# Crediting the 24 places of an output ring ahead of the row scatters instead of behind them, in a mixture-of-experts kernel

### Which function is being tuned?

```python
x = x + xattn(layernorm(x), ctx)                  # blockwise fp8-rounded product, per batch
h = layernorm(x)
scores = sigmoid(h @ gate_w.T)                    # 64 experts in 8 groups
topk_idx = top8(masked(scores + e_bias))          # best 4 groups, then best 8 experts of a token
w = scores[topk_idx] / sum * 2.5
for e in range(64):                               # 176 hidden units per expert
    y += (silu(h @ Wg[e].T) * (h @ Wu[e].T)) @ Wd[e].T * w[e]
out = x + y + shared_expert(h)                    # 352 hidden units
```

### What does the change do?

The one instruction that adds 24 to `y_home` moves in POOL's stream from behind the 64 row scatters to a place ahead of the waits that precede them. Nothing else changes; lines from L536 to L556 have a number higher by one afterwards.

```diff
@@ -533,6 +533,7 @@
                 pool.wait_ge(rank_st[k % 2], (k // 2 + 1) * C * 16)
                 pool.sem_inc(ranks_in, 1)
 
+            pool.sem_inc(y_home, YRING)
             pool.wait_ge(xf_ok, C)
             pool.wait_ge(cw_ok, 1)
             pool.wait_ge(dest_ok, 1)
@@ -554,7 +555,6 @@
                     out=ret, out_offset=bass.IndirectOffsetOnAxis(ap=idx[:, place:place + 1], axis=0),
                     in_=y[:, place, :], in_offset=None, bounds_check=ROWS - 1, oob_is_err=False).then_inc(y_out[r], 16)
 
-            pool.sem_inc(y_home, YRING)
             pool.wait_ge(filled, TOPK * 16)
             for r in range(R):
                 send_home(0, r, r)
```

### What did one profiled run look like?

How to read it: one execution, slowest core, us unless ns; L and a number is a source line. 1 busy time by engine, 2 the same in 40 slices (tenths; PEclk the granted TensorE clock), 3 DMA queues, 4 the chain that set the end, 5 groups by cost and what they waited for, 6 DMA issues and landing times.

```text
span 397.4 us, 8503 instructions
## 1 busy us (share of the span) xinstructions
PE 273.3 (69%) x1485; PEld 217.9 (55%) x1486; DVE 269.2 (68%) x732; ACT 170.4 (43%) x409; POOL 170.2 (43%) x194
## 2 busy tenths in 40 slices
PE   0003299778761000099999999997899999997791
PEld 0002174435660000088888888886678888886640
DVE  3899879946520000278888888886678888887676
ACT  1152344210231000056766676665566766675400
POOL 7034402267677777534443333343234333343200
PEclk9999999989967555589999999999999999999996
DMA  7992000025984333237456676777877485779955
GB/s 227 422 426 117 1 1 2 0 92 182 324 269 172 145 138 135 109 100 217 130 180 203 191 218 211 232 233 235 245 227 241 137 280 166 223 223 391 396 179 174
DMA packets 38412, 77.43 MB, mean 195 GB/s; under 512 B 6318, under 2 KB 23450, under 8 KB 36605
## 3 DMA queue, kind: packets, MB, share of 16 engines
q1 hardware_dynamic: 17308, 41.11, 31.0%
q10 hardware_dynamic: 12960, 16.23, 14.9%
q0 software_dynamic: 8128, 19.94, 13.4%
HBM read 47.71 MB, written 32.16 MB: 201 GB/s over the span
## 4 chain that ended last, share of the span: by engine, by line
PE 38%; issue 14%; DVE 11%; DMA 11%; POOL 9%; SPq 3%; DVEq 1%; ACT 1%; POOLq 0%; ACTq 0%
PE bank L1215 15%; PE bank L1254 14%; POOL xs L543 9%; PE bank L1240 4%; PE bank L1209 3%; DMA d_ring<-w_down 3%; DMA rows<-xs 3%; DMA xs<-xw,sidx 2%; DMA s_int<-ret 1%; DVE x L1033 1%; DVE gtop L846 1%; DVE x L1024 1%; SPq L400 1%; DMA early_c<-w_gu 1%; DVE gu_lo L348 1%
## 5 line engine op out<-in xcount | busy, mean ns | idle before, releaser
L553 POOL DMA_INDIRECT ret<-early,idx x84 | 81.5, 971 | 132.3 <-DVE early L1014 126.9
L1254 PE MATMUL bank<-d_ring,early_c 88*128 x336 | 89.6, 389 | 1.1 <-issue 0.7
L348 DVE TENSOR_TENSOR gu_lo<-early_c,gu_hi 128x704 fp32r<-128x704 f32 x87 | 76.8, 883 | 0.8 <-ACT gu_hi L344 0.6
L543 POOL DMA_INDIRECT xs<-xw,sidx x64 | 63.1, 985 | 27.4 <-issue 26.0
L1240 PE MATMUL bank<-ident,early_t 128*88 128x128 f32 x168 | 33.5, 281 | 53.8 <-DVE early_t L361 53.5
L344 ACT ACTIVATE gu_hi<-early_c 128x704 fp32r x87 | 68.0, 782 | 5.6 <-SPq L407 5.6
L670 ACT ACTIVATE early_c<-bank 88x256 f32<-88x256 f32 x84 | 32.1, 382 | 86.6 <-PE bank L1240 86.6
L1254 PEld LDWEIGHTS bank<-d_ring,early_c 88*128 88x128 f32 x336 | 58.5, 192 | 11.3 <-issue 5.0
L1215 PE MATMUL bank<-gu_hi,r_hi 128*128 128x352 f32 x170 | 62.5, 368 | 2.0 <-DVE r_lo L354 2.0
L1011 DVE SCALAR_TENSOR_TENSOR idx<-beyond,rows 128x1 int32 x84 | 13.2, 157 | 62.5 <-POOLq L557 49.9
L1215 PE MATMUL bank<-gu_hi,r_lo 128*128 128x352 f32 x170 | 55.5, 327 | 0.0
(11 more groups left out here) (231 smaller groups left out, 301.7 us busy)
## 6 DMA issues: line engine op xcount, KB each, us to landing
rows<-xs ACTq DMA_DIRECT2D x90, 176.0 KB
early_c<-w_gu SPq DMA_DIRECT2D x37, 352.0 KB
ret<-late SPq DMA_DIRECT2D x8, 1024.0 KB, 15.0
d_ring<-w_down SPq DMA_DIRECT2D x36, 176.0 KB
xc<-ret SPq DMA_DIRECT2D x2, 1024.0 KB, 7.2
s_int<-ret SPq DMA_DIRECT2D x2, 1024.0 KB, 9.4
ret<-early,idx POOLq DMA_INDIRECT x84
xc<-x SPq DMA_DIRECT2D x2, 512.0 KB, 4.2
```

The lines of the kernel that those rows point to most:

```text
L348: v.tensor_tensor(gu_lo[:, b:b + 1, :], gu_ring[:, bass.ds(nth % R, 1), :], gu_hi[:, b:b + 1, :].bitcast(fp32), ALU.subtract).then_inc(glo ...
L543: pool.indirect_dma_start(out=xs, out_offset=bass.IndirectOffsetOnAxis(ap=sidx[:, c, at:at + 1], axis=0), in_=xw[:, c, :], in_offset=None, ...
L553: pool.indirect_dma_start(out=ret, out_offset=bass.IndirectOffsetOnAxis(ap=idx[:, place:place + 1], axis=0), in_=y[:, place, :], in_offset ...
L1254: ins = pe.matmul(OB[b][:, 0:H], iT[:, b, s, :], d_ring[:, place, s, :], start=(s == 0), stop=(s == 1))
```

### How long did it take before?

| | us |
|---|---|
| median of 3 runs | 399.45 |
| lowest and highest of the 3 | 398.95, 399.61 |
| the profiled execution | 399.22 |
| its span | 397.4 |
| PE busy | 273.3 (69%) |
| DVE busy | 269.2 (68%) |
| ACT busy | 170.4 (43%) |
| POOL busy | 170.2 (43%) |

### What was predicted before the run?

One stall of about 50 us, DVE waiting for a credit behind POOL's scatters, was taken to bound the kernel. Sum: 399.2 - 47.2 (stall) + 0 (ring) + 0.5 (clock) + 0.7 (send lag) = 353.2 us, range 351 to 360.

### Faster or slower?

New time over old: 0.888, so faster.

| | before | after |
|---|---|---|
| median us | 399.2 (4 runs, 398.88 to 399.61) | 354.48 (4 runs, 353.74 to 355.48) |
| the profiled execution, us | 399.22 | 353.74 |
| its span, us | 397.4 | 351.5 |

The ratio is 0.888, 95% interval 0.886 to 0.891: faster, by 44.7 us. 353.2 was forecast, in a range of 351 to 360.

A forecast was written before the change was run, and what follows sets the result against it.

The forecast's parts named there:

- steps 1 and 2: Loop start: DVE resumes at 117.0, ACT waits 2.3 us for the fourth rank at 125.4; gain 47.2 us.
- step 1: Loop start: DVE goes on at 117.0, so ACT reaches the load of tile 8 at about 123.1 us.
- steps 3 and 4: Loop during and after the scatters: later ranks cause no further stop, and the ring of 24 outputs costs nothing.
- step 4: Ring at DVE's step 24: first send lands 2.6 us after starting, about 171; slack 5.7 us, cost 0, bound 2.4.
- step 5: TensorE's clock after PE's pause at 124 to 126 us: slower products cost 0.5 us, 1.3 at worst.
- step 6: POOL's 20 outputs to catch up from 166.6, level near 226; stretched weight transfers cost 0.7 us, at most 4.
- step 3: Loop behind the gate: later ranks come every 10.3 us, each 9 us or more ahead; no further stop.
- signs of being wrong: L534 wait at 136 or later; credit wait at step 24; POOL DMAs over 0.99 us; sends draining behind last tile.
- signs of being right: Among them: one ACT stop of 2 to 3 us, scatters ending near 167, sends at 1.3 to 1.7 us until 226.
- first rival: Late scatters and crowded DMAs: the forecast's mechanism at its upper bounds, 359.7 us; chance 0.17.
- POOL is shut out by DVE: Scatters beside the loop: every L348 (0.88 us per step) holds POOL off, giving 379 us; chance 0.03.
- Slower than before: Same lockout of POOL for longer than L348: at 45% of POOL's time, 402 us; chance 0.02.

The follow-up runs named there:

- the runs with 60 instructions: Kernel before plus 60 unused VectorE subtractions ahead of DVE's first step: two SBUF operands 404.1 us; second operand in PSUM 400.1 us; kernel before 397.2 in that job.

### Why was the prediction right?

**The stall (steps 1 and 2).** Right as a mechanism, and 1.1 us off in size. "This time is firm" was the step that failed: the fourth rank came at 126.5, not 125.4, since the scatters at 113.67 and 120.66 took 1.53 and 1.50 us. Each had started in an L348. The second is one that the running loop puts there and the standing one didn't. The first is not: it is the last L348 of the front part, which the kernel before has too, and there no scatter started in it.

```profile
113.67 1.53 POOL L544 DMA_INDIRECT xs<-xw,sidx  x1 [0.30 <-issue]
...
113.46 0.89 DVE L348 TENSOR_TENSOR gu_lo<-early_c,gu_hi 128x704 fp32r<-128x704 f32 x1 [0.64 <-ACT gu_hi L344]
```

```profile
111.66 0.89 DVE L348 TENSOR_TENSOR gu_lo<-early_c,gu_hi 128x704 fp32r<-128x704 f32 x1 [0.63 <-ACT gu_hi L344]
```

In this execution the front part came 1.9 us later (L361 at 118.53, 116.65 before), so that its last L348 met a scatter's start. That half of the delay looks like chance: in the five traces with an early credit the fourth rank came between 125.5 and 126.8. The late front part also made ACT reach the load of tile 8 some 1.7 us after step 1's 123.1; the gate hid it. The gain was 46.1 us instead of 47.2.

**Later ranks and the ring (steps 3 and 4).** Right that neither holds the loop up, with less to spare than I said. The ranks came every 11.4 us ((172.1 - 126.5) / 4) instead of 10.3. The first credit of a send (L565) came at 177.94, 4.9 us behind the start of the first send where step 4 had 2.6, and DVE's L1011 of step 24 at 180.55: 2.6 us of slack, not 5.7. I had named crowded transfers as the danger. The DMA share in 140:170 us was 0.77 to 0.84, under the 0.86 that I worked out, and POOL stood only 0.6 us for landings during all scatters. Of the 5.5 us by which the eighth rank was late, 4.4 lie in the starts of the scatters (the last at 168.35, 163.96 before), which the stretched DMAs explain (68.4 us busy instead of 63.1). The other 1.1 is the landing of the last scatter, 3.7 us instead of 2.6.

The waits do name a credit three times, at steps 23, 27 and 39, first at 23:

```profile
178.61 0.16 DVE L1011 SCALAR_TENSOR_TENSOR idx<-beyond,rows 128x1 int32 x1 [0.69 <-POOLq L565]
```

That step's credit is the 24th, which was there from the start; those of steps 27 and 39 had come 6.7 and 17.6 us earlier. Every fourth step stands some 0.6 us or more there, because DVE's sequencer loads its registers (L340); another step's credit came by chance in that gap.

**The clock (step 5).** Zero instead of 0.5: tile 3's down product, behind the gate, took 1.13 us, not the 1.79 of the earlier trace rows, and the granted clock of 123 to 131.8 us was 1.00, the 2.4 GHz level, after a mean of 0.67 in 114.2 to 123 us, in which PE was busy for 7.7 of 8.8 us. The clock did not fall in the pause.

**The lag of the sends (step 6).** POOL was level with DVE at 244 us, not at 226: its DMAs were longer, and each send waits for the fourth one before it. The stretch where weights limit cost 0.9 us more than before (tiles 40 to 52), and 0.7 were forecast. Its waits (L680 for L407) were 8.5 us, in 201:248, against 8.2.

**Not in the sum:** 1.5 us between tiles 8 and 20. In 136:170 us DVE's L1011 stood 3.3 us in four "issue" waits, against 2.4 in 182:215.5 before; that is 0.9 of the 1.5, and the rest I can't place. The waits also name a rank there once, for 0.5 us:

```profile
147.91 0.34 ACTq L637 DMA_DIRECT2D rows<-xs  x1
148.87 0.38 ACT L670 ACTIVATE early_c<-bank 88x256 f32<-88x256 f32 x1 [0.47 <-POOLq L534]
```

But the load ahead of that L670 was under way at 147.91, and the rank that came at 148.84 was not one it needed; the L670 of the next tile stands 0.46 us for PE. No rank held the loop again, as step 3 has it. The register loads ahead of L1011 took up to 0.93 us:

```profile
L340 DVEq TENSOR_LOAD <-quad_tab x10: 597/776/931, 137.9 to 225.8; - x10
```

Before, in the same steps (182:282 us), it was 595/599/608. Why they are longer is not settled; no run was made for it. Against that 1.2 us came back at the end, near the planes. So the forecast landed 0.5 us from the profiled execution by luck, with two errors that nearly cancel: the gate came 1.1 us later, and behind it the loop lost 0.2 us on balance instead of 1.2. One of the prediction's own signs of being wrong came true (scatters and sends longer than 0.99 us), and two of its signs of being right did not: the scatters ended at 172 and not near 167, and the sends had caught up at 244 and not at 226. In step 5 the worst case was mis-added (0.76 and half as much again make 1.1, not 1.3); it enters only the first rival's 359.7.

**The rivals.** "POOL is shut out by DVE" was nearer the truth than its chance of 0.03 says. The mechanism exists; its price was overdrawn. I let every step cost POOL a whole L348 (0.88 us); in fact only a DMA that starts inside one pays, and only for what is left: 64 scatters were busy for 68.4 us instead of 63.1, and 84 sends for 86.9 instead of 81.5. The rows that I held against it couldn't decide it. The scatters at 104.98 and 106.27 had started 0.23 and 0.50 us before their L348, and a send before nearly always started 0.86 us behind DVE's output (L1014), 0.06 us after L348 was over: 79 of the 84 fell into the L354 that follows. The rule of the Trainium skill that stood beside it ("SBUF — State Buffer", "Who interferes with whom") agrees with the runs with 60 instructions, 1.15 us against 0.98, where POOL is the second to issue. No run shows it for the other order: the 37 L348 of the changed kernel that start while a POOL DMA runs last 0.88 to 0.89 us like the rest. "Slower than before" needed 45% of POOL's time; 5.3 of 68.4 is 8%.

No version here beats the changed kernel. A kernel in which L348 never meets a POOL DMA was not tried.

### What carries over to other kernels?

A credit, like any semaphore increment, is given when its engine's stream gets there; put it where the resource becomes free, not where its owner next has time. When a stall goes, follow each engine to the wait that is next, and count what the work that was idle beside it will now do to those who worked. And a row that shows two things side by side clears them of a conflict only if they met in the order that would hurt.

### What did the runs show of the hardware?

- An indirect DMA of POOL that starts while VectorE works on two operands in SBUF (128x704 or 128x512 floats) waits for the end of that instruction and then takes some 0.85 us (0.98 undisturbed); with one operand in PSUM it takes 0.98 wherever it starts, 32 times of 32. VectorE isn't slowed by it: L348 lasts 882 ns on average, 883 before.
- A copy within SBUF of 128x512 floats costs such a start 0.05 us at most in these runs; the copy pays instead, 0.69 us in place of 0.43 for one in six.
- POOL's next DMAs can fall into step with VectorE's instructions, so that every one pays the same.
- A row load of 176 KB beside this loop's traffic: asked for 5.0 us ahead, it costs PE 0.5 us of waits in 140:300 us; asked for 3.3 us ahead, 23.5. Beside the planes' loads 5.0 us are too few (6.4 us of waits) and 7.4 don't quite do (2.5).
